# A router with an operand in PSUM and one sum over ties, shared down products right behind product 3, routed ones four chunks behind

## The chip, the cores and the metric

The kernel runs on the 8 cores of one Trainium2 chip. Every core runs the same program on its own inputs; two cores share a sequence and each writes half of its rows. Nothing passes between cores. The metric is the device time of the slowest core in microseconds (us), lower is better.

## What is computed

The model is a chain of blocks over x of 4 x 256 tokens, 256 wide:

```
x = x + 0.5 * moe(layernorm(x))        # first mixture of experts
x = x + rope_attention(layernorm(x))
x = x + 0.5 * moe(layernorm(x))        # second one, same weights
x = x + 0.5 * lora_ffn(layernorm(x))
x = x + landmark_attention(layernorm(x))
x = x + 0.5 * lora_ffn(layernorm(x))
```

The mixture has 16 routed experts of width 176 and a shared one of width 352. Its router is

```
scores = sigmoid(x @ gate_w.T)                    # 16 per token
group  = max of each group of 4 experts; the best 2 groups stay
idx    = top 4 of the scores that stay (ties: the lower index)
w      = scores[idx] / sum(scores[idx])
h1, h3 = x @ W1.T, x @ W3.T                       # per expert
y      = (silu(h1) * h3 * w) @ W2.T, summed; the shared expert has no w
```

## The kernel before, in words

**Mixture.** All hidden units, shared ones first, are cut into CH = 25 chunks of 128. The first SC = 3 are shared, 22 are routed. Each float32 matrix is split in two bf16 parts, high and low, and a product is three bf16 matmuls. "Product c" (`up(c)`, matmuls at L501) is the 12 matmuls of 256 columns that give h1 and h3 of chunk c in one of SLOTS = 4 PSUM banks; "down product c" (`down(c)`, L536) is the 6 matmuls that add its output to psY. Between them lie, for chunk n: `silu(n)` on ScalarE (L453); `gated(n)` on VectorE, silu x h3 (L335 for shared, L337 for routed chunks), which also frees the PSUM bank (`h_free`), so that product n+4 waits for it; for routed chunks `combined(n)` (L342), the product with the router's weights from PSUM (psC); `high(n)` on ScalarE (L462), the bf16 high part; `gated_low(n)` on VectorE (L349), the low part, for which down product n waits.

**Weights.** The first mixture also loads and splits them. SyncE issues one DMA of 384 KB per chunk into 10 staging slots; ScalarE casts it to the high part (`split`, L1331) and GpSimd subtracts for the low part, three operations per chunk (L1317). VectorE does both for chunk 1 (`split_high`, `split_low`). Product c waits for two of GpSimd's three. The second mixture finds the weights split.

**Order.** It is written out by hand. TensorE's loop runs over c: product c, at c = COMB_AT = 8 two transposes that bring the router's result to psC (L555), and from c = LAG = 6 on down product c - LAG; the last six follow behind the loop. VectorE first does the router (`routing`, L376 to L425, small operations of 32 elements on 128 partitions, most of them linked by a semaphore to the one before), with `gated` and `gated_low` of the first chunks put in between by hand, and then for n = 3 to 24: `combined(n)`, `gated_low(n - 1)`, `gated(n + AHEAD)` with AHEAD = 4. ScalarE has `silu(n + AHEAD)`, `high(n)`, one weight split, in the same loop.

**Layer norm.** VectorE takes statistics (L234, L237) and adds eps (L240), GpSimd raises to -0.5 (`ln_pool`, L268), VectorE writes the normalised rows (L248), TensorE transposes them (L285), ScalarE takes the high part (L444), VectorE the float32 copy (L323). In the second mixture the rows come from PSUM, and ScalarE first copies x out of PSUM (`take_x`, L299). `keep_warm` (L275) are matmuls without use, put where TensorE would be idle.

## Time and profile before

| | us |
|---|---|
| median of 3 runs | 206.88 (206.46 to 225.86) |
| the profiled execution | 206.99 |
| its span, slowest core (core 2) | 205.2 |
| spans of the other cores | 203.0 to 204.6 |
| TensorE busy, share of the span | 183.0, 89% |
| VectorE | 140.0, 68% |
| ScalarE | 104.9, 51% |
| GpSimd | 63.6, 31% |

All rows below are of core 2 unless a line says otherwise; times in them are microseconds from the start of its span. Of core 2's span the first mixture takes 0 to 66, rope attention 66 to 102, the second mixture 102 to 158 and the rest 158 to 205. Matmul rows overlap: matmuls of 256 columns start 0.11 apart though each is shown with 0.27. In the chain of waits the last 0.16 of a matmul row is left out at the front, so its times are later by 0.16 than those of the timeline.

### The profile page before, as it was taken

The page shows a single profiled execution, that of the slowest core. Times are in us where ns is not written, and L with a number is a line of the kernel's source. Part 1 is how long each engine was busy: PE and PEld are TensorE (multiplying, and loading weights), DVE is VectorE, ACT ScalarE, POOL GpSimd, SP SyncE. Part 2 cuts the span into 40 slices and gives each one's busy share as a digit, 9 for nine tenths or more (in the row PEclk, how much of TensorE's full clock was granted, in tenths as well). Part 3 has the DMA queues.
Part 4 walks back from the last instruction along what each step waited for, and adds up shares of the span by engine and source line. Part 5 has one row for each costly group of instructions (what it writes and reads, how often), then busy time and mean ns, then how long its engine had stood idle before and what let it go on. Part 6 is the DMA issues. An engine that isn't in the chain of part 4 may idle for free.

```text
span 205.2 us, 4247 instructions; the slowest of 8 cores (203.0 to 205.2 us)
## 1 busy us (share of the span) xinstructions
PE 183.0 (89%) x1597; PEld 139.1 (68%) x1597; DVE 140.0 (68%) x382; ACT 104.9 (51%) x245; POOL 63.6 (31%) x95
## 2 busy tenths in 40 slices
PE   7694699999999999897999999999999988898782
PEld 2372588888886354676649898888886646457540
DVE  1678979766768588998256936554658578978652
ACT  2366929776535168998145424233345103659410
POOL 0579999999960105000010000000000104710010
PEclk9999999999999999999699999999999999999998
DMA  5999977699000000000000000000000000000000
GB/s 104 275 290 335 357 238 170 187 280 308 32 0 3 0 0 2 3 0 3 0 0 5 0 3 0 3 0 0 5 0 0 3 0 0 0 0 3 5 0 26
DMA packets 4772, 13.55 MB, mean 66 GB/s; under 512 B 656, under 2 KB 1296, under 8 KB 4624
## 3 DMA queue, kind: packets, MB, share of 16 engines
q1 hardware_dynamic: 4752, 13.28, 21.8%
q8 instruction: 13, 0.21, 0.4%
q14 instruction: 7, 0.06, 0.1%
HBM read 13.14 MB, written 0.13 MB: 65 GB/s over the span
## 4 chain that ended last, share of the span: by engine, by line
PE 60%; DVE 16%; ACT 8%; POOL 5%; DMA 5%; issue 3%; SPq 2%; DVEq 0%; ACTq 0%
PE pp L501 28%; PE pp L536 14%; DMA scratch<-in_wall 5%; POOL w_lo L1317 5%; ACT scratch L700 3%; PE pp L275 2%; ACT scratch L709 2%; DVE scratch L666 2%; PE pp L821 2%; PE pp L952 2%; DVE nmax L660 1%; PE pp L766 1%; DVE stats L234 1%; PE pp L736 1%; DVE xn L250 1%
## 5 line engine op out<-in xcount | busy, mean ns | idle before, releaser
L501 PE MATMUL pp<-xT_hi,w_hi 128*128 128x256 bf16 x200 | 53.9, 273 | 5.2 <-POOL w_lo L1317 5.0
L501 PE MATMUL pp<-xT_hi,w_lo 128*128 128x256 bf16 x200 | 54.0, 273 | 0.3 <-POOL w_lo L1317 0.3
L501 PE MATMUL pp<-xT_lo,w_hi 128*128 128x256 bf16 x200 | 53.5, 272 | 0.0
L1317 POOL TENSOR_TENSOR w_lo<-scratch,w_hi 128x256 bf16<-128x256 f32 x72 | 50.0, 731 | 2.9 <-ACT w_hi L1331 2.8
L268 POOL TENSOR_TENSOR lnt<-lnt,cf 128x2 f32<-128x2 f32 (+1 forms) x6 | 4.1, 690 | 117.9 <-DVE lnt L240 117.9
L453 ACT ACTIVATE silu<-pp 128x256 f32<-128x256 f32 x50 | 18.8, 381 | 35.0 <-PE pp L501 34.9
L337 DVE TENSOR_TENSOR QKT<-silu,pp 128x256 f32<-128x256 f32 x44 | 18.4, 419 | 22.5 <-ACT silu L453 21.9
L536 PE MATMUL pp<-w_hi,ghi 128*128 128x256 bf16 x100 | 27.2, 272 | 0.8 <-DVE glo L349 0.8
L536 PE MATMUL pp<-w_hi,glo 128*128 128x256 bf16 x100 | 27.2, 272 | 0.0
L536 PE MATMUL pp<-w_lo,ghi 128*128 128x256 bf16 x100 | 27.2, 272 | 0.0
L349 DVE TENSOR_TENSOR glo<-g,ghi 128x256 bf16<-128x256 f32 x50 | 26.7, 535 | 0.4
L462 ACT ACTIVATE ghi<-g 128x256 bf16<-128x256 f32 x50 | 20.5, 411 | 10.4 <-DVE g L342 7.0
L501 PEld LDWEIGHTS pp<-xT_hi,w_hi 128*128 128x128 bf16 x200 | 19.3, 98 | 9.6 <-POOL w_lo L1317 6.0
L1331 ACT ACTIVATE w_hi<-scratch 128x768 bf16<-128x768 f32 x24 | 20.0, 836 | 3.4 <-DMA scratch<-in_wall 3.4
L501 PEld LDWEIGHTS pp<-xT_hi,w_lo 128*128 128x128 bf16 x200 | 19.6, 98 | 2.8 <-POOL w_lo L1317 0.5
L501 PEld LDWEIGHTS pp<-xT_lo,w_hi 128*128 128x128 bf16 x200 | 19.6, 99 | 2.2
L342 DVE TENSOR_TENSOR g<-QKT,pp 128x256 f32<-128x256 f32 x44 | 18.2, 415 | 4.0 <-PE pp L555 4.0
L700 ACT ACTIVATE scratch<-pp,nmax 128x256 f32<-128x256 f32 (+1 forms) x48 | 17.6, 493 | 3.0 <-DVE nmax L660 3.0
L275 PE MATMUL pp<-w_hi 128*128 128x512 bf16 x71 | 18.1, 379 | 0.0
L660 DVE TENSOR_REDUCE nmax<-pp 128x4 f32<-128x1024 f32 (+1 forms) x12 | 12.4, 1040 | 2.8 <-PE pp L766 2.6
L779 PE MATMUL pp<-cf,scratch 128*128 128x128 f32 x80 | 12.0, 278 | 1.6 <-DVE scratch L666 1.5
L666 DVE TENSOR_TENSOR scratch<-pp,scratch 128x512 bf16<-128x512 f32 x20 | 13.0, 684 | 0.4 <-ACT scratch L709 0.2
(186 smaller groups left out, 289.3 us busy)
## 6 DMA issues: line engine op xcount, KB each, us to landing
scratch<-in_wall SPq DMA_DIRECT2D x25, 384.0 KB, 6.7
wm<-in_wmisc SPq DMA_DIRECT2D x1, 2312.0 KB, 14.1
cf<-in_const_f SPq DMA_DIRECT2D x1, 353.0 KB, 6.1
x<-in_x SPq DMA_DIRECT2D x2, 128.0 KB, 3.0
cb<-in_const_bf SPq DMA_DIRECT2D x1, 224.0 KB, 6.9
out<-x_own SPq DMA_DIRECT2D x1, 128.0 KB, 1.7
cf<-in_const_f SPq DMA_DIRECT2D x1, 74.0 KB, 3.7
gate<-in_gate SPq DMA_DIRECT2D x1, 16.0 KB, 4.5
```

Of the source, the lines that this page charges most:

```text
L275: nc.tensor.matmul(ps, src[:, 0:P], src[:, P:P + 512], start=True, stop=True)
L337: nc.vector.tensor_tensor(u_s[n % (2 * SLOTS)], silu_s[n % SLOTS], h3(n), ALU.mult).then_inc(S["h_free"], 1)
L342: nc.vector.tensor_tensor(g_s[n % SLOTS], u_s[n % (2 * SLOTS)], psC, ALU.mult).then_inc(S["g"], 1)
L349: nc.vector.tensor_tensor(glo_s[s], g_s[n % SLOTS], ghi_s[s], ALU.subtract).then_inc(S["glo"], 1)
L453: nc.scalar.activation(silu_s[n % SLOTS], h1(n), ACT.Silu).then_inc(S["silu"], 1)
L462: nc.scalar.activation(ghi_s[n % G_SLOTS], g_s[n % SLOTS], ACT.Copy).then_inc(S["ghi"], 1)
L501: return nc.tensor.matmul((h1(c), h3(c))[m], w[:, at], xs[:, k * SEQ:(k + 1) * SEQ], start=first, stop=last, skip_group_check=(c == 0))
L536: mm = nc.tensor.matmul(psY[q], tile(g[s], q, P), w[:, at], start=(S is moe[1] and c == n == 0), stop=(c == CH - 1 and n == 2), skip_group ...
L666: nc.vector.tensor_tensor(PT_lo[m % 4], psPT[m % 3], PT_hi[m % 4], ALU.subtract).then_inc(S["PT_lo"], 1)
L700: e = nc.scalar.activation(Pr[q][:, (2 * a + c) * nk:(2 * a + c + 1) * nk], psS[q][:, a * 512 + c * nk:a * 512 + (c + 1) * nk], ACT.Exp, b ...
L1317: nc.gpsimd.tensor_tensor(w_lo[:, at], tile(w_stage[c % STAGES], m), w_hi[:, at], ALU.subtract).then_inc(w_lo_done, 1)
L1331: nc.scalar.activation(w_hi[:, c * CW:(c + 1) * CW], w_stage[c % STAGES], ACT.Copy).then_inc(w_hi_done, 1)
```

## The change

- The router: its values go in part to PSUM (psG, names ending in `_ps`), and nearly every operation on two tensors has one there. The group rank is one reduction over two stacked masks. The running sum over ties (four steps, L408) becomes one reduction over overlapping windows of 16, 512 elements per partition. `gated(1)` stands behind it, `gated(2)` and `gated(3)` ahead of the result, and `gated_low(1)`, `gated(4)` and `gated_low(2)` behind it.
- The order in the first mixture: down products 0, 1 and 2 follow products 3, 4 and 5; the result is transposed behind product 6; down product c - 4 follows product c from c = 7 on; AHEAD is 3. The second mixture keeps 4, 8 and 6.
- The start: identity and gate are loaded through ScalarE's queue, ahead of its table load; GpSimd makes the powers -0.5 and 0.5 with two memsets and no longer waits for the constants; x is added to psY ahead of the transposes (L489), and 3 matmuls without use stand there instead; VectorE casts chunk 1 behind the copies of x.
- The second mixture: rows are centred only, and TensorE multiplies them with a diagonal matrix of the roots, made by VectorE in two operations, which transposes and scales at once; `take_x` stands behind the high parts.

The diff, without renames, slices that only follow, and the removed constants:

```diff
+WARM_WEIGHTS = 3
...
-AHEAD = 4
-COMB_AT = 8
-LAG = COMB_AT - SC + 1
+AHEAD = 3, 4
+COMB_AT = 6, 8
+LAG = 4, 6
...
         ident2 = sb("ident2", P)[:, :]
+        root_diagonal = slots("root_diagonal", NT, P)
+        powers = lnt[:, 2 * NT:4 * NT]
...
-            nc.gpsimd.tensor_tensor(rstd[:, 0:n], var_eps[:, 0:n], c_("minus_half")[:, 0:n], ALU.pow).then_inc(ln_root, 1)
+            nc.gpsimd.tensor_tensor(rstd[:, 0:n], var_eps[:, 0:n], powers[:, 0:n], ALU.pow).then_inc(ln_root, 1)
...
+                    part = xn[:, q * D + k * P:q * D + (k + 1) * P]
                     if k == 0:
                         pe.wait_ge(S["xn"], q + 1)
-                    tp = nc.tensor.transpose(tile(psT[k], q, P), xn[:, q * D + k * P:q * D + (k + 1) * P], ident)
+                    if S is moe[1]:
+                        pe.wait_ge(S["xn"], NT + q + 1)
+                        tp = nc.tensor.matmul(tile(psT[k], q, P), part, root_diagonal[q], start=True, stop=True,
+                                              skip_group_check=True)
+                    else:
+                        tp = nc.tensor.transpose(tile(psT[k], q, P), part, ident)
                 tp.then_inc(S["tp"], 1)
...
         def moe_vector(dve, S, src, ready, order=range(NT), split_high=lambda: None, split_low=lambda: None):
-            ln_vector(dve, S, src, ready, order=order)
-            split_high()
+            ln_vector(dve, S, src, ready, order=order, normalise=S is moe[0])
+            if S is moe[1]:
+                root_ready(dve, S)
+                for q in range(NT):
+                    nc.vector.tensor_scalar(root_diagonal[q], ident, root_of(q), None, ALU.mult).then_inc(S["xn"], 1)
 
...
                 nc.vector.tensor_copy(tile(xTf, k, SEQ), moe_psT[k][:, 0:SEQ]).then_inc(S["xtf"], 1)
+            split_high()
...
-            routing(dve, S, gated, gated_low)
+            ahead = AHEAD[moe.index(S)]
+            routing(dve, S, gated, gated_low, ahead)
...
+        def routing(dve, S, gated, gated_low, ahead):
...
-            col = [rsmall[:, k * NT * E:(k + 1) * NT * E] for k in range(6)]
-            gmax, grank = col[0][:, 0:NT * NGRP], col[0][:, NT * NGRP:2 * NT * NGRP]
-            gm3 = gmax.rearrange("p (t g) -> p t g", g=NGRP)
-            link(nc.vector.tensor_reduce(gmax, sc4, axis=AX, op=ALU.max))
+            te = lambda c: c.rearrange("p (t e) -> p t e", e=E)
+            masked, wts, wts_low = (rsmall[:, k * NT * E:(k + 1) * NT * E] for k in range(3))
+            gmax, left = rsmall[:, 3 * NT * E:3 * NT * E + NT * NGRP], rsmall[:, 4 * NT * E:4 * NT * E + NT]
+            gmax_ps, grank_ps, top_ps = (psG[:, 256 + k * 16:256 + k * 16 + n] for k, n in enumerate((NT * NGRP, NT * NGRP, NT * 8)))
+            equal_ps, above_ps, rank_ps, wsum_ps = (psG[:, 320 + k * NT * E:320 + k * NT * E + n]
+                                                    for k, n in enumerate((NT * E, NT * E, NT * E, NT)))
+
+            link.free(nc.vector.tensor_reduce(gmax, sc4, axis=AX, op=ALU.max))
+            link(nc.vector.tensor_reduce(gmax_ps, sc4, axis=AX, op=ALU.max))
             shape = [P, NT, NGRP, NGRP]
-            other, own = gm3.unsqueeze(2).broadcast_to(shape), gm3.unsqueeze(3).broadcast_to(shape)
-            equal_, above_, a = (r[:, 0:NT * NGRP * NGRP].rearrange("p (t e j) -> p t e j", t=NT, j=NGRP) for r in run)
+            other = gmax_ps.rearrange("p (t g) -> p t g", g=NGRP).unsqueeze(2).broadcast_to(shape)
+            own = gmax.rearrange("p (t g) -> p t g", g=NGRP).unsqueeze(3).broadcast_to(shape)
+            equal_ = equal_ps.rearrange("p (t e j) -> p t e j", t=NT, j=NGRP)
+            before_ = run[2][:, 0:2 * NT * NGRP * NGRP].rearrange("p (t e s j) -> p t e s j", t=NT, s=2, j=NGRP)
             lower = c_("lt4").rearrange("p (e j) -> p e j", j=NGRP).unsqueeze(1).broadcast_to(shape)
-            link.free(nc.vector.tensor_tensor(above_, other, own, ALU.is_gt))
-            link(nc.vector.tensor_tensor(equal_, other, own, ALU.is_equal))
-            link(nc.vector.tensor_tensor(a, equal_, lower, ALU.mult))
-            link(nc.vector.tensor_tensor(a, a, above_, ALU.add))
-            link(nc.vector.tensor_reduce(grank, a, axis=AX, op=ALU.add))
-            te = lambda c: c.rearrange("p (t e) -> p t e", e=E)
-            masked, above, equal, wts = col[1], col[2], col[3], col[4]
-            rank4 = grank.rearrange("p (t g) -> p t g", g=NGRP).unsqueeze(3).broadcast_to([P, NT, NGRP, E // NGRP])
+            link.free(nc.vector.tensor_tensor(equal_, other, own, ALU.is_equal))
+            link(nc.vector.tensor_tensor(before_[:, :, :, 0], other, own, ALU.is_gt))
+            link(nc.vector.tensor_tensor(before_[:, :, :, 1], equal_, lower, ALU.mult))
+            link(nc.vector.tensor_reduce(grank_ps.rearrange("p (t g) -> p t g", g=NGRP),
+                                         before_.rearrange("p t e s j -> p t e (s j)"), axis=AX, op=ALU.add))
+            rank4 = grank_ps.rearrange("p (t g) -> p t g", g=NGRP).unsqueeze(3).broadcast_to([P, NT, NGRP, E // NGRP])
             link(nc.vector.scalar_tensor_tensor(masked.rearrange("p (t g e) -> p t g e", g=NGRP, e=E // NGRP), rank4,
                                                 float(TOPG), sc4, ALU.is_lt, ALU.mult))
             gated(0)
-            top = col[5][:, 0:NT * 8]
             for t in range(NT):
-                link.free(nc.vector.max(top[:, 8 * t:8 * t + 8], masked[:, t * E:(t + 1) * E]))
...
+                link.free(nc.vector.max(top_ps[:, 8 * t:8 * t + 8], masked[:, t * E:(t + 1) * E]))
             link.wait()
-            fourth = top.rearrange("p (t k) -> p t k", k=8)[:, :, TOPK - 1:TOPK].broadcast_to([P, NT, E])
-            ties = [r.rearrange("p (t e) -> p t e", t=NT) for r in run[0:2]]
-            for r in ties:
-                link.free(nc.vector.memset(r[:, :, 0:8], 0.0))
-            link.free(nc.vector.tensor_tensor(te(above), te(masked), fourth, ALU.is_gt))
-            link.free(nc.vector.tensor_tensor(te(equal), te(masked), fourth, ALU.is_equal))
-            link(nc.vector.tensor_tensor(ties[0][:, :, 8:], te(masked), fourth, ALU.is_equal))
+            fourth = top_ps.rearrange("p (t k) -> p t k", k=8)[:, :, TOPK - 1:TOPK].broadcast_to([P, NT, E])
+            ties = run[0][:, 0:NT * 2 * E].rearrange("p (t e) -> p t e", t=NT)
+            link.free(nc.vector.memset(ties[:, :, 0:E], 0.0))
+            link.free(nc.vector.tensor_tensor(te(above_ps), te(masked), fourth, ALU.is_gt))
+            link(nc.vector.tensor_tensor(ties[:, :, E:], te(masked), fourth, ALU.is_equal))
             gated_low(0)
-            left, wsum = col[0][:, 0:NT], col[0][:, NT:2 * NT]
-            link.free(nc.vector.tensor_reduce(left, te(above), axis=AX, op=ALU.add))
-            for k in range(4):
-                src, dst = ties[k % 2], ties[(k + 1) % 2]
-                link(nc.vector.tensor_tensor(dst[:, :, 8:], src[:, :, 8:], src[:, :, 8 - 2 ** k:8 + E - 2 ** k], ALU.add))
-                if k % 2:
-                    gated(1 + k // 2)
+            ending_here = ties[:, :, 1:1 + E]
+            ending_here = bass.AP(ending_here.tensor, ending_here.offset, [*ending_here.ap, [1, E]])
+            link.free(nc.vector.tensor_reduce(left, te(above_ps), axis=AX, op=ALU.add))
+            link.free(nc.vector.tensor_reduce(te(rank_ps), ending_here, axis=AX, op=ALU.add))
+            link.wait()
+            gated(1)
             link(nc.vector.tensor_scalar(left, left, -1.0, float(TOPK), ALU.mult, ALU.add))
             for t in range(NT):
-                link.free(nc.vector.scalar_tensor_tensor(tile(wts, t, E), ties[0][:, t, 8:], left[:, t:t + 1],
-                                                         tile(equal, t, E), ALU.is_le, ALU.mult))
+                link.free(nc.vector.scalar_tensor_tensor(tile(wts_low, t, E), tile(rank_ps, t, E), left[:, t:t + 1],
+                                                         ties[:, t, E:], ALU.is_le, ALU.mult))
             link.wait()
-            gated_low(1)
-            link(nc.vector.tensor_tensor(wts, wts, above, ALU.add))
-            link(nc.vector.tensor_tensor(wts, wts, score[:, :], ALU.mult))
+            link(nc.vector.tensor_tensor(equal_ps, wts_low, above_ps, ALU.add))
+            link(nc.vector.tensor_tensor(wts, equal_ps, score[:, :], ALU.mult))
+            gated(2)
+            link(nc.vector.tensor_reduce(wsum_ps, te(wts), axis=AX, op=ALU.add))
+            link(nc.vector.reciprocal(wsum_ps, wsum_ps))
             gated(3)
-            link(nc.vector.tensor_reduce(wsum, te(wts), axis=AX, op=ALU.add))
-            link(nc.vector.reciprocal(wsum, wsum))
-            gated(4)
             shape = [P, NT, E, P // E]
             c4 = comb[:, :].rearrange("p (t e r) -> p t e r", t=NT, r=P // E)
             nc.vector.tensor_tensor(c4, te(wts).unsqueeze(3).broadcast_to(shape),
-                                    wsum.unsqueeze(2).unsqueeze(3).broadcast_to(shape), ALU.mult).then_inc(S["comb"], 1)
+                                    wsum_ps.unsqueeze(2).unsqueeze(3).broadcast_to(shape), ALU.mult).then_inc(S["comb"], 1)
+            gated_low(1)
+            gated(4)
             gated_low(2)
-            for n in range(5, SC + AHEAD):
+            for n in range(5, SC + ahead):
...
+            if S is moe[1]:
+                take_x(act, S, NT, rope, [(tile(x, q), rope_core.psP[q]) for q in range(NT)])
...
-            for n in range(SC + 1, SC + AHEAD):
+            for n in range(SC + 1, SC + ahead):
                 silu(n)
                 split_for(n - 1)
             for n in range(SC, CH):
-                if n + AHEAD < CH:
-                    silu(n + AHEAD)
+                if n + ahead < CH:
+                    silu(n + ahead)
                 high(n)
-                split_for(n + AHEAD - 1)
+                split_for(n + ahead - 1)
...
 
+                for q in range(NT):
+                    pe.wait_ge(ld_x[q], 16)
                 pe.wait_ge(ident2_set, 1)
                 for q in range(NT):
                     nc.tensor.matmul(psY[q], ident2, tile(x, q), start=True, stop=False, skip_group_check=True)
+
+            if S is moe[0]:
+                add_x()
+            ln_tensor(pe, S, moe_psT)
...
             if S is moe[0]:
-                add_x()
+                keep_warm(WARM_WEIGHTS, src=zeros)
...
-                if c == COMB_AT:
+                if S is moe[0] and SC <= c < 2 * SC:
+                    down(c - SC)
+                if c == COMB_AT[moe.index(S)]:
                     pe.wait_ge(S["comb"], 1)
                     for q in range(NT):
                         mm = nc.tensor.transpose(tile(psC, q, P), tile(comb, q, P), ident)
                     mm.then_inc(S["combT"], 1)
-                if c >= LAG:
-                    down(c - LAG)
-            for c in range(CH - LAG, CH):
+                if c >= lag and not (S is moe[0] and c - lag < SC):
+                    down(c - lag)
+            for c in range(CH - lag, CH):
                 down(c)
...
-            sp.dma_start(cf[:, 0:FIRST], cf_in[:, 0:FIRST]).then_inc(ld_ident, 16)
...
-                if c == 0:
-                    sp.dma_start(gate[:, :], gate_in).then_inc(ld_gate, 16)
...
-            pool.wait_ge(ld_ident, 16)
+            nc.gpsimd.memset(powers[:, 0:NT], -0.5).then_inc(made_by_pool, 1)
+            nc.gpsimd.memset(powers[:, NT:2 * NT], 0.5).then_inc(made_by_pool, 1)
+            pool.wait_ge(made_by_pool, 2)
...
+            nc.scalar.dma_start(cf[:, 0:FIRST], cf_in[:, 0:FIRST]).then_inc(ld_ident, 16)
+            nc.scalar.dma_start(gate[:, :], gate_in).then_inc(ld_gate, 16)
```

## Rows read from the trace of the kernel before

**Rows 1.** Spans and granted clock by core

```profile
core 2: 205.2 us, clock 0.988
```

**Rows 2.** Page: the chain that ended last, shares of the span by line

```profile
PE pp L501 28%; PE pp L536 14%; DMA scratch<-in_wall 5%; POOL w_lo L1317 5%; ACT scratch L700 3%; PE pp L275 2%; ACT scratch L709 2%; DVE scratch L666 2%; PE pp L821 2%; PE pp L952 2%; DVE nmax L660 1%; PE pp L766 1%; DVE stats L234 1%; PE pp L736 1%; DVE xn L250 1%
```

**Rows 3.** That chain in order of time: start, us, what

```profile
35.99 1.31 PE pp L501 x12
37.30 0.66 PE pp L536 x6
```

**Rows 4.** Timeline of TensorE, first mixture: start, us, instruction [idle before <-releaser]

```profile
25.79 0.27 PE L501 MATMUL pp<-xT_hi,w_hi 128*128 128x256 bf16 x1 [1.78 <-POOL w_lo L1317]
...
29.06 0.38 PE L555 MATMUL pp<-cf,comb 128*128 128x128 f32 x2
```

**Rows 5.** Timeline of VectorE, first mixture, from the router on

```profile
16.14 0.42 DVE L335 TENSOR_TENSOR g<-silu,pp 128x256 f32<-128x256 f32 x1 [0.39 <-ACT silu L453]
...
17.11 0.70 DVE L401 TENSOR_TENSOR rsmall<-rsmall 128x32 f32<-128x32 f32 x1
...
25.23 0.42 DVE L337 TENSOR_TENSOR QKT<-silu,pp 128x256 f32<-128x256 f32 x1
...
29.48 0.42 DVE L342 TENSOR_TENSOR g<-QKT,pp 128x256 f32<-128x256 f32 x1 [0.69 <-PE pp L555]
```

**Rows 6.** Timeline of VectorE, the same router in the second mixture

```profile
111.12 0.42 DVE L335 TENSOR_TENSOR g<-silu,pp 128x256 f32<-128x256 f32 x1 [0.35 <-ACT silu L453]
...
111.88 0.18 DVE L401 TENSOR_TENSOR rsmall<-rsmall 128x32 f32<-128x32 f32 x1
...
112.20 0.42 DVE L349 TENSOR_TENSOR glo<-g,ghi 128x256 bf16<-128x256 f32 x1
```

**Rows 7.** Timeline of VectorE, third stage: a reduction over 256 elements

```profile
164.75 0.40 DVE L1234 TENSOR_REDUCE lsmall<-ltmp 128x16 f32<-128x256 f32 x1
```

**Rows 8.** Timeline of ScalarE, first mixture

```profile
14.92 0.84 ACT L1331 ACTIVATE w_hi<-scratch 128x768 bf16<-128x768 f32 x1 [0.79 <-DMA scratch<-in_wall]
15.67 0.64 ACT L453 ACTIVATE silu<-pp 128x256 f32<-128x256 f32 x2
```

**Rows 9.** Timeline of VectorE, end of the first mixture

```profile
58.08 0.95 DVE L349 TENSOR_TENSOR glo<-g,ghi 128x256 bf16<-128x256 f32 x1
...
61.34 0.42 DVE L337 TENSOR_TENSOR QKT<-silu,pp 128x256 f32<-128x256 f32 x1 [0.88 <-ACT silu L453]
...
62.01 0.42 DVE L349 TENSOR_TENSOR glo<-g,ghi 128x256 bf16<-128x256 f32 x1
```

**Rows 10.** Timeline of TensorE, end of the first mixture

```profile
60.72 0.27 PE L536 MATMUL pp<-w_hi,ghi 128*128 128x256 bf16 x1
...
62.57 0.27 PE L536 MATMUL pp<-w_hi,ghi 128*128 128x256 bf16 x1 [0.38 <-DVE glo L349]
...
65.77 0.27 PE L536 MATMUL pp<-w_hi,glo 128*128 128x256 bf16 x1
```

**Rows 11.** Line L349 from 30 to 59: duration ns min/median/max, first and last start

```profile
L349 DVE TENSOR_TENSOR glo<-g,ghi x16: 418/740/947, 30.5 to 58.1; 128x256 bf16<-128x256 f32 x16
```

**Rows 12.** Timeline of GpSimd: chunks 4 to 24

```profile
15.84 43.72 POOL L1317 TENSOR_TENSOR w_lo<-scratch,w_hi 128x256 bf16<-128x256 f32 x63 [0.59 <-ACT w_hi L1331]
```

**Rows 13.** Timeline of SyncE: the two issues that move

```profile
1.63 0.42 SPq L1294 DMA_DIRECT2D cf<-in_const_f  x1
...
2.57 0.43 SPq L1301 DMA_DIRECT2D gate<-in_gate  x1
```

**Rows 14.** Timelines of TensorE, VectorE and GpSimd at the second mixture's layer norm

```profile
104.33 0.72 POOL L268 TENSOR_TENSOR lnt<-lnt,cf 128x2 f32<-128x2 f32 x1 [23.82 <-DVE lnt L240]
...
105.09 0.99 DVE L248 TENSOR_SCALAR xn<-pp,mv,lnt 128x256 f32<-128x256 f32 x2 [0.84 <-POOL lnt L268]
...
107.11 0.39 PE L501 MATMUL pp<-xT_hi,w_hi 128*128 128x256 bf16 x2 [0.20 <-ACT xT_hi L444]
```

**Rows 15.** Timeline of VectorE, fourth stage: ones times root, twice

```profile
170.94 0.47 DVE L1021 TENSOR_SCALAR ones_root<-cf,lnt 128x128 f32<-128x128 f32 x2
```

More of the change, by code:

```diff
@@ L356, in moe_vector @@
                     gated_low(n - 1)
-                if n + AHEAD < CH:
-                    gated(n + AHEAD)
+                if n + ahead < CH:
+                    gated(n + ahead)
             gated_low(CH - 1)
@@ L436, in moe_scalar @@
                 nc.scalar.activation(ident2, ident, ACT.Copy, scale=2.0).then_inc(ident2_set, 1)
-            else:
-                take_x(act, S, NT, rope, [(tile(x, q), rope_core.psP[q]) for q in range(NT)])
             split(range(0, 1))
@@ L1390, in constants @@
     put(f, CF, "ones", np.ones(P))
-    put(f, CF, "minus_half", [-0.5] * NT)
-    put(f, CF, "half", [0.5] * NT)
     for name, n in (("lt4", NGRP), ("lt8", LE)):
```

20 lines of the change are left out of this document (10 added, 10 removed).

## Prediction

> **What bounds the kernel now.** I first took the spans by core: core 2 is the slowest with 205.2 us at nearly full clock [rows 1], so neither the throttle nor one odd core explains the time. The page's chain by line then shows where it lies: the products (L501) and down products (L536) carry 42% of it [rows 2], nearly all in the two mixtures. The chain in order of time shows their beat in the steady part of both: 1.31 for a product, 0.66 for a down product, 1.97 a chunk, with TensorE never waiting [rows 3]. In the second mixture that holds from the first product to the last, so a quicker router there is worth nothing. What can be won or lost lies in the first mixture, at its opening, where TensorE does wait, and at its end.
>
> The timeline names GpSimd for the wait ahead of product 7, which starts at 25.79 [rows 4]. I read it otherwise. Product 7 reuses the PSUM bank that `gated(3)` frees, and `gated(3)` runs from 25.23 to 25.65 [rows 5]; 0.14 later the product starts. The weights of chunk 7 were long there: GpSimd works without a pause from 15.84 at 43.72 / 63 = 0.694 an operation, 2.08 a chunk [rows 12], which puts chunk 7 at 24.2. So the router, which holds back `gated(1)` to `gated(3)`, bounds the opening. It is slow there for another reason than its work: the same operation on two SBUF tensors takes 0.70 in the first mixture [rows 5] and 0.18 in the second [rows 6], where GpSimd is idle. `gated_low`, also on two SBUF tensors, takes 0.42 alone [rows 6] and 0.42 to 0.95, median 0.74, beside GpSimd [rows 11]; `gated`, with one operand in PSUM, takes 0.42 in either [rows 5, 6]. I call the duration of a `gated_low` D.
>
> **The new opening.** ScalarE sets its start: it casts chunk 4 at 14.92, when the DMA has landed, and `silu(0)` follows at 15.67 [rows 8]. `gated(0)` at 16.14 had waited for it [rows 5], so the router's faster first six operations gain nothing on this core. From `gated(0)` to `gated_low(0)` the undisturbed router takes 1.08 [rows 6]; one operation of 0.1 falls away, so `gated_low(0)` starts at 17.12. With D = 0.74 the next one issues 0.66 later, at 17.78. The window reduction is not in the trace. 256 elements take 0.40 [rows 7] and 32 take 0.18 [rows 6], about 1 ns an element, so 512 take 0.65 (bounds 0.40 and 0.80, twice the row); with the reduction of 0.1 ahead and a link of 0.03 it ends at 18.56. Then, at 0.34 from one `gated` to the next operation and about 0.2 for each small one: `gated(1)` to 18.90, four steps (two of them in pairs, 1.06) to 19.96, `gated(2)` to 20.30, sum and reciprocal 0.42 and `gated(3)` to 21.06, the result to 21.40. Small operations with an operand in PSUM stand in no row beside GpSimd; I price them by the undisturbed 0.18, because `gated` and `combined` of 256 columns are not stretched, with 0.70 as the other end.
>
> Behind the result comes `gated_low(1)`: 21.40 + D + 0.14 = 22.28. But down product 1 now stands in front of product 5 on TensorE, with every later product queued behind it. So TensorE waits from about 19.9, when product 4 is over (down product 0 waits for `gated_low(0)`, to 18.0), until 22.28. From there: down product 1 and product 5 to 24.25, down product 2 and product 6 to 26.21, the transposes 0.22, product 7 to 27.74. `combined(3)` starts 0.42 behind the start of the transposes [rows 4, 5], 26.63; `gated(6)` and `combined(4)` stand ahead of `gated_low(3)`, 27.63, and down product 3 can start at 27.63 + 0.74 + 0.14 = 28.51. With product 8 TensorE stands at 30.48. Before, it stood at 29.94 with the same work less one down product of 0.66 (29.06 + 0.22 + 0.66 [rows 4]). The new opening is ahead by only 0.12.
>
> **The steady part.** Let E be the time when product n + 3 is issued. At the end of the kernel before's loop E = 60.72 [rows 10], `gated` starts at 61.34 and `gated_low` at 62.01 with D = 0.42 [rows 9], and TensorE takes it at 62.57 [rows 10]: E + 1.43 + D. Before, that down product had two products' time more. With AHEAD 3 and a distance of 4, `gated_low(n)` stands behind `gated(n + 3)`, and down product n is wanted at E + 1.97. It is in time only for D up to 0.54, and the median is 0.74. Where it is late, two chunks take 1.43 + D + 0.66 + 1.31 = 3.40 + D, so a chunk takes 2.07. There is a pull to that value: if TensorE's loop is quicker than GpSimd's 2.08, VectorE comes earlier in each GpSimd operation and D grows; if slower, D falls. Balance is at D = 0.76. From E(9) = 32.44 thirteen chunks at 2.07 give 59.4, where GpSimd ends (15.84 + 43.72 = 59.56 [rows 12]); the last two go at 1.97: E(24) = 63.3, against 60.72 with two down products fewer done.
>
> **The end.** Before: from E, 1.85 to the first down product that VectorE paces, five of them at 0.66, the last issued by 65.88 [rows 10], E + 5.16. With AHEAD 3 there are four behind the same 1.85: E + 4.50 = 67.8. The first mixture is 1.9 longer.
>
> **The rest.** The second mixture's layer norm: centring (0.99 for two [rows 14]) moves into the time in which GpSimd works (104.33 to 105.05 [rows 14]), which itself starts some 0.4 later behind the first centring; the two diagonals take 0.47 [rows 15]. That puts the transposes level or 0.1 earlier, and ScalarE takes the high part without `take_x` ahead of it. I take 0.25 off the first product at 107.11 [rows 14]; bounds 0 and 0.5. DMAs: two issues of 0.42 and 0.43 [rows 13] leave SyncE's queue, so chunks 1 on are issued 0.9 earlier, but their bytes still go through the same DMA engines; I take 0.2, bounds 0 and 0.9. They go ahead of ScalarE's first table load, whose cover is the wait for x; uncovered they would cost 0.9. The three idle matmuls, the memsets, the earlier addition of x and the later cast of chunk 1 cost nothing: the wait of ScalarE for chunk 4 lies behind them.
>
> The Trainium skill, *SBUF — State Buffer*, "Who interferes with whom", has VectorE with two SBUF inputs and a reading GpSimd exclude one another for a whole instruction. By that a `gated_low` could wait for all of a GpSimd operation, D up to 0.42 + 0.69 = 1.11, and a chunk would take 2.26; the trace agrees with the exclusion but shows 0.95 at most [rows 11].
>
> **Sum.** +1.9 - 0.25 - 0.2 = +1.45 on the profiled 206.99 gives 208.4. The median of the runs is 0.1 lower: 208.3.
>
> **Rivals.**
> *Pair in time (faster).* If `gated_low` falls between GpSimd operations, D stays at 0.42. The opening gains 3 x 0.32 = 0.96, E(8) = 29.5, and no later stall comes: E(24) = 29.5 + 16 x 1.965 = 61.0, end 65.5, 0.4 earlier than before. With the rest, 206.1; with the DMAs' whole 0.9, 205.4. It decides at D = 0.54. For it: half of the kernel's own cycle lies low. Against: the median, and the pull.
> *Worst lock (slower).* D at 0.95: a chunk takes 2.17, 13 x 0.1 = 1.3 more, the opening 0.6 more: 210.3. With 0.05 for each of 14 PSUM operations, 211.
> *The PSUM operand does not help.* Then six operations between `gated(0)` and the result keep 0.6 to 0.7 in place of 0.18, some 2.7 more ahead of down product 1: 211. Against it stand the `gated` rows.
>
> **How the numbers follow.** Forecast 0.52 (207.3 to 209.4), pair in time 0.30 (205 to 207.3), worst lock 0.11, no help 0.05, something else 0.02. Two percent, about what a measurement tells from no change, is 4.1 us: under 202.7 nothing leads (0.02), over 211.0 only the tails of the last rivals (0.06), within 0.92. The range 205.6 to 209.9 leaves out the far tails of both signs.
>
> **What would show it.** Right: a wait of over 2 us ahead of the second down product; in the loop a wait ahead of most down products, a beat near 2.07 until GpSimd ends and 1.97 after; `gated_low` near 0.75 each; the statistics of rope attention at 67 to 68 instead of 65.75. Router operations near 0.2. Wrong: a beat of 1.97 throughout, or the second down product before 21.5.

## The result, and the profile after

The changed kernel takes 209.88 us (median of 4 runs, 209.32 to 211.13) against 206.88 for the kernel before on the same chip: the ratio is 1.0148, 95% interval 1.0104 to 1.0193. It is slower, by 3.0 us where 1.4 had been forecast; by 2% it counts as no change. Later series put before at 207.3 to 207.7 (medians of 10 to 19 runs) and the changed kernel at 209.92, with the ratio 1.0116 (1.0079 to 1.0154), so the change costs 2.3 us there. Of the first 3.0 some 0.4 to 0.8 lies in a low median of before.

Lines of the page: busy time by engine, the granted clock in 40 slices, the chain by line, and two groups of instructions:

```profile
span 208.0 us, 4247 instructions; the slowest of 8 cores (204.3 to 208.0 us)
PE 187.8 (90%) x1597; PEld 140.7 (68%) x1604; DVE 135.5 (65%) x374; ACT 105.0 (51%) x245; POOL 63.9 (31%) x97
...
PEclk9978999999999999999999999999999999888886
...
PE pp L523 29%; PE pp L558 15%; DMA scratch<-in_wall 3%; ACT scratch L724 3%; PE pp L278 3%; ACT scratch L733 3%; PE pp L845 2%; PE pp L976 2%; DVE scratch L690 2%; PE pp L790 1%; PE pp L760 1%; PE pp L803 1%; DVE xn L253 1%; DVE stats L237 1%; PE pp L1291 1%
...
L1340 POOL TENSOR_TENSOR w_lo<-scratch,w_hi 128x256 bf16<-128x256 f32 x72 | 50.1, 732 | 3.5 <-ACT w_hi L1354 3.5
L558 PE MATMUL pp<-w_hi,ghi 128*128 128x256 bf16 x100 | 27.2, 272 | 2.9 <-DVE glo L362 2.9
```

VectorE works 4.5 us less than before (135.5 against 140.0) and the kernel is slower. The products (L523) and down products (L558) have 29% and 15% of the chain, 28% and 14% in [rows 2], now with waits of down products for `gated_low` (L362). The slowest core is now core 6; the profiled execution took 209.75.

To see where the time went, each core's span is cut at the first aggregate (L237 before, L240 after) of every layer norm. Medians over the 8 cores of one execution each, in us, worked out from the VectorE timelines of both kernels:

| stage | before | after |
|---|---|---|
| start to the end of the first mixture | 66.2 | 67.8 |
| rope attention | 35.78 | 35.78 |
| second mixture | 55.58 | 55.94 |
| the two stages behind it | 9.61, 27.14 | 9.61, 27.14 |
| the last | 9.08 | 9.45 |

The sum is 1.6 + 0.36 + 0.37 = 2.3 on a median core. The first row is where the argument of the forecast lay; the third and the last had been forecast at -0.25 and 0. How well do these figures repeat? A second execution of the changed kernel has 68.6, 35.8, 55.94, 9.6, 27.15 and 9.24. The second mixture repeats to 0.01, and so does the loop of the first one: from `silu(8)` to `silu(24)` it takes 33.05 on the median core of either. What differs is the opening, with `silu(8)` at 29.8 and 30.6. So an end of the first mixture read from a single execution is uncertain by some 0.8. `silu(0)` itself starts at a median of 14.7 before and 15.3 after; on core 2, where it starts at 15.67 and 15.73, the first mixture is 1.54 longer.

**The opening, core 2.** VectorE's timeline, which answers to [rows 5]:

```profile
16.19 0.42 DVE L348 TENSOR_TENSOR g<-silu,pp 128x256 f32<-128x256 f32 x1 [1.18 <-ACT silu L470]
...
16.86 0.18 DVE L417 TENSOR_TENSOR pp<-rsmall,pp 128x32 f32<-128x32 f32 x1
...
17.17 0.58 DVE L362 TENSOR_TENSOR glo<-g,ghi 128x256 bf16<-128x256 f32 x1
...
17.77 0.68 DVE L423 TENSOR_REDUCE pp<-run 128x32 f32<-128x512 f32 x1
18.48 0.42 DVE L348 TENSOR_TENSOR g<-silu,pp 128x256 f32<-128x256 f32 x1
...
19.42 0.20 DVE L431 TENSOR_TENSOR pp<-rsmall,pp 128x32 f32<-128x32 f32 x1
19.88 0.42 DVE L348 TENSOR_TENSOR g<-silu,pp 128x256 f32<-128x256 f32 x1
...
20.99 0.41 DVE L439 TENSOR_TENSOR comb<-rsmall,pp 128x256 f32<-128x256 f32 x1
21.32 0.42 DVE L362 TENSOR_TENSOR glo<-g,ghi 128x256 bf16<-128x256 f32 x1
```

and the chain behind it:

```profile
21.40 0.35 DVE glo L362
21.75 0.14 issue
21.88 0.82 PE pp L558 x6
```

Operations with one operand in PSUM take 0.18 to 0.20 beside the working GpSimd, where the one on two SBUF tensors in [rows 5] took 0.70. But the result is not what TensorE waits for now. It waits for the `gated_low(1)` behind it, at 21.32, and down product 1 starts at 21.88, after TensorE has stood still for 1.87.

**The steady part.** The chain in order of time, core 6 (lines of the middle and of the end), and GpSimd's timeline on core 2; they answer to [rows 3] and [rows 12]:

```profile
45.73 1.31 PE pp L523 x12
47.04 0.76 PE pp L558 x6
...
59.46 0.76 PE pp L558 x6
...
61.53 0.66 PE pp L558 x6
```

```profile
11.63 47.75 POOL L1340 TENSOR_TENSOR w_lo<-scratch,w_hi 128x256 bf16<-128x256 f32 x69 [0.58 <-ACT w_hi L1354]
```

A product still takes 1.31, but each down product 0.76 and not 0.66: TensorE stands still for 0.10 in every chunk, 2.07 in place of 1.97. At 11.63 + 47.75 = 59.4 GpSimd is through on core 2 (59.8 on core 6), and the next down product takes 0.66 again on either. The line of `gated_low` on core 2 between 30 and 59 shows the lock, beside [rows 11] (418, 740 and 947 ns, scattered); columns: least, median and largest duration in ns, first and last start:

```profile
L362 DVE TENSOR_TENSOR glo<-g,ghi x14: 740/752/871, 31.2 to 58.1; 128x256 bf16<-128x256 f32 x14
```

None of the 14 is short any more. The forecast's balance was at 0.76.

**The second layer norm, core 0.** Timelines of all engines in the changed kernel:

```profile
103.98 0.48 DVE L329 TENSOR_SCALAR root_diagonal<-cf,lnt 128x128 f32<-128x128 f32 x2 [0.46 <-POOL lnt L271]
104.42 1.13 PE L291 MATMUL pp<-root_diagonal,xn 128*128 128x128 f32 x8 [0.25 <-DVE root_diagonal L329]
...
105.60 0.38 PE L523 MATMUL pp<-xT_hi,w_hi 128*128 128x256 bf16 x2
...
106.54 0.39 PE L523 MATMUL pp<-xT_hi,w_hi 128*128 128x256 bf16 x2 [0.34 <-ACT xT_hi L459]
```

The product with the diagonal is 8 matmul records in 1.13. The stage's first aggregate is at 102.30, so the second half of product 0 starts 4.24 behind it.

### The profile page after: what moved, and what is told of

Read it like the earlier page. It is cut to its first block, busy times and chain, and to the rows that moved or that the text cites. A ratio compares the mean times of both kernels' runs of the same rounds, so it can differ in the third digit from the quotient of the medians.

```text
span 208.0 us, 4247 instructions; the slowest of 8 cores (204.3 to 208.0 us)
## 1 busy us (share of the span) xinstructions
PE 187.8 (90%) x1597; PEld 140.7 (68%) x1604; DVE 135.5 (65%) x374; ACT 105.0 (51%) x245; POOL 63.9 (31%) x97
## 4 chain that ended last, share of the span: by engine, by line
PE 64%; DVE 16%; ACT 9%; issue 5%; DMA 3%; SPq 0%; POOL 0%; DVEq 0%; ACTq 0%
PE pp L523 29%; PE pp L558 15%; DMA scratch<-in_wall 3%; ACT scratch L724 3%; PE pp L278 3%; ACT scratch L733 3%; PE pp L845 2%; PE pp L976 2%; DVE scratch L690 2%; PE pp L790 1%; PE pp L760 1%; PE pp L803 1%; DVE xn L253 1%; DVE stats L237 1%; PE pp L1291 1%
## 5 line engine op out<-in xcount | busy, mean ns | idle before, releaser
L523 PE MATMUL pp<-xT_hi,w_hi 128*128 128x256 bf16 x200 | 54.6, 276 | 2.5 <-ACT xT_hi L459 1.6
L523 PE MATMUL pp<-xT_hi,w_lo 128*128 128x256 bf16 x200 | 54.8, 276 | 0.4 <-POOL w_lo L1340 0.3
L523 PE MATMUL pp<-xT_lo,w_hi 128*128 128x256 bf16 x200 | 54.2, 276 | 0.0
L271 POOL TENSOR_TENSOR lnt<-lnt 128x2 f32<-128x2 f32 (+1 forms) x6 | 4.1, 688 | 118.9 <-DVE lnt L243 118.9
L558 PE MATMUL pp<-w_hi,ghi 128*128 128x256 bf16 x100 | 27.2, 272 | 2.9 <-DVE glo L362 2.9
L558 PE MATMUL pp<-w_hi,glo 128*128 128x256 bf16 x100 | 27.2, 272 | 0.0
L558 PE MATMUL pp<-w_lo,ghi 128*128 128x256 bf16 x100 | 27.2, 272 | 0.0
L362 DVE TENSOR_TENSOR glo<-g,ghi 128x256 bf16<-128x256 f32 x50 | 26.4, 527 | 0.5
L523 PEld LDWEIGHTS pp<-xT_hi,w_hi 128*128 128x128 bf16 x200 | 19.6, 99 | 6.2 <-ACT xT_hi L459 2.6
L523 PEld LDWEIGHTS pp<-xT_hi,w_lo 128*128 128x128 bf16 x200 | 19.8, 99 | 3.4 <-POOL w_lo L1340 0.9
L523 PEld LDWEIGHTS pp<-xT_lo,w_hi 128*128 128x128 bf16 x200 | 19.8, 100 | 2.5
L278 PE MATMUL pp<-w_hi 128*128 128x512 bf16 x64 | 17.3, 390 | 0.5 <-issue 0.2
L558 PEld LDWEIGHTS pp<-w_hi,ghi 128*128 128x128 bf16 x100 | 9.7, 97 | 8.2 <-issue 6.1
L803 PE MATMUL pp<-cf,scratch 128*128 128x128 f32 x80 | 12.7, 291 | 1.2 <-DVE scratch L690 1.0
```

The source lines that it names most:

```text
L278: nc.tensor.matmul(ps, src[:, 0:P], src[:, P:P + 512], start=True, stop=True)
L362: nc.vector.tensor_tensor(glo_s[s], g_s[n % SLOTS], ghi_s[s], ALU.subtract).then_inc(S["glo"], 1)
L523: return nc.tensor.matmul((h1(c), h3(c))[m], w[:, at], xs[:, k * SEQ:(k + 1) * SEQ], start=first, stop=last, skip_group_check=(c == 0))
L558: mm = nc.tensor.matmul(psY[q], tile(g[s], q, P), w[:, at], start=(S is moe[1] and c == n == 0), stop=(c == CH - 1 and n == 2), skip_group ...
L803: mm = nc.tensor.transpose(psPT[m % 3][:, c * P:(c + 1) * P], Pr[j % 2][:, at:at + P], ident)
```

## Experiments

Each experiment is the changed kernel with one edit, unless said otherwise. "End" is the first aggregate of rope attention, the median over the 8 cores of one execution: 66.2 before, 67.8 and 68.6 in two executions of the changed kernel.

### Five chunks behind

```diff
-LAG = 4, 6
+LAG = 5, 6
```

> The changed kernel with routed down products of the first mixture five chunks behind instead of four; nothing else differs. Theory A (a down product four behind waits for its gated_low, and VectorE falls into step with GpSimd): the beat goes from 2.07 to 1.97 a chunk, silu(24) comes 1 to 1.7 us earlier, and the statistics of rope attention start 1.0 to 1.7 us earlier than in the changed kernel. Rival B (the loss sits in the opening and in the second mixture, and the beat is GpSimd's own pace): the beat stays at 2.07 and the time moves by less than 0.3 us.

206.48 us (6 runs), ratio to before 0.9938 (0.9901 to 0.9975); the end is 65.75, 2.05 earlier than with a distance of four (2.9 against the second execution), more than the 1.0 to 1.7 expected. The loop from `silu(8)` to `silu(24)`, which repeats better, takes 31.5 in place of 33.05 on the median core. That one number turns the slower kernel into one that is faster than before by 0.6%. The chain of core 0, then of core 2, in the same stretch:

```profile
43.05 0.66 PE pp L558 x6
43.71 1.31 PE pp L523 x12
45.02 0.66 PE pp L558 x6
45.67 1.31 PE pp L523 x12
```

```profile
42.34 0.66 PE pp L558 x6
43.00 1.42 PE pp L523 x12
44.41 0.66 PE pp L558 x6
...
45.10 1.48 PE pp L523 x12
```

No down product waits on either core. On core 2 TensorE has caught up with GpSimd, and it is the product that takes 1.42, since it needs the chunk's low weights; the beat is 2.08 again, but from another cause and at an earlier place: the end is bounded by GpSimd's pace and not by a delay behind it. So the rival's beat is there on such cores, and still the loss is gone. `silu(9)` to `silu(20)` come at 1.97 on five cores, at 2.02 to 2.09 on three. `gated_low` on core 2:

```profile
L362 DVE TENSOR_TENSOR glo<-g,ghi x14: 417/420/954, 31.0 to 58.2; 128x256 bf16<-128x256 f32 x14
```

### GpSimd writes and reads nothing

```diff
-                    nc.gpsimd.tensor_tensor(w_lo[:, at], tile(w_stage[c % STAGES], m), w_hi[:, at],
-                                            ALU.subtract).then_inc(w_lo_done, 1)
+                    nc.gpsimd.memset(w_lo[:, at], 0.0).then_inc(w_lo_done, 1)
```

> The changed kernel with GpSimd's subtractions, which read SBUF, replaced by memsets of the low part of the weights: the low part is zero for all chunks but one. Semaphores and order stay. Theory A (GpSimd's reading subtraction stretches gated_low from 0.42 to about 0.76): every gated_low takes 0.42 and the beat falls to 1.97 a chunk at the same distance of four. Rival B (gated_low is late for the chain through ScalarE, whatever GpSimd does): the beat stays above 2.0.

207.18 us (one run), the end at 66.6. This kernel leaves out the low part of the weights for all chunks but one, so its result is less exact. The distance is still four. `gated_low` on core 2, its chain, and GpSimd:

```profile
L362 DVE TENSOR_TENSOR glo<-g,ghi x15: 416/418/419, 31.0 to 58.6; 128x256 bf16<-128x256 f32 x15
```

```profile
42.37 1.31 PE pp L523 x12
43.67 0.66 PE pp L558 x6
44.33 1.31 PE pp L523 x12
45.64 0.66 PE pp L558 x6
```

```profile
39.29 0.82 POOL L1340 MEMSET w_lo<- 128x256 bf16 x3 [1.15 <-ACT w_hi L1353]
```

Every `gated_low` takes 0.42 and the beat is 1.97 at a distance of four. GpSimd still writes the same tiles; what is gone is its reading, and with it more than half of its busy time (0.31 an operation in place of 0.73), and this run can't part the two. Together the two experiments show the mechanism from both sides: give the down product one chunk more, or take the reader away, and the 0.10 goes.

### The order of before

```diff
-AHEAD = 3, 4
+AHEAD = 4, 4
-LAG = 4, 6
+LAG = 6, 6
```

> The changed kernel with the routed part of the first mixture in the order of before: VectorE gates four chunks ahead (AHEAD 4) and down products run six chunks behind (LAG 6); shared down products still right behind product 3, router, layer norm and DMAs as changed. Theory A (the distance of four is what costs): the loss of the first mixture is gone, the first statistics of rope attention come at a median of 65.7 over the cores, as with a distance of five, and the time is 206.5 to 207.0. Rival (the early shared down products, which every later product stands behind, cost too): the end of the first mixture stays between 66.5 and 67.8, and the time at 208 or more.

207.26 us (10 runs), ratio 1.0000 (0.9979 to 1.0021), the end at 65.9. `gated_low` is as long as in the changed kernel, 734 ns at the median on core 2, and costs nothing at this distance. The time lies above the 206.5 to 207.0 expected. The shared down products are still early here, so the early three are not what loses; the rival is out.

### The new router alone, in the kernel before

The edit is the function `routing` of the change in the kernel before, with the order of `gated` and `gated_low` that stands in it; all else is as before.

> The kernel before with only the new router, and its order of gated and gated_low (1, 2 and 3 ahead of the result); distances 4, 8 and 6 as before. Theory A (the router holds back the opening through gated(1) to gated(3)): product 7 starts 1.5 to 2.5 us earlier than at 25.8, and the first mixture ends 0.5 to 1.0 us earlier, where the weights of the last chunks set the end. Rival B (the waits named for GpSimd are truly its own): product 7 stays within 0.3 us and the end does not move.

206.65 us (6 runs), ratio 0.9937 (0.9899 to 0.9975), the end at 66.2 as before. On core 2 the silu of product 7 starts at 24.83, against 27.30 in the kernel before: 2.5 earlier (1.8 at the median over the cores). That bears out the forecast's reading that the router, and not the GpSimd that the timeline names, held product 7 back. The loop then runs at GpSimd's pace and the end does not move. The median time moved by more than any stage of the one profiled execution does; where that comes from I leave open.

### The old router in the changed kernel

The reverse: `routing` of before (running sums, all operands in SBUF) with everything else as changed. The order of `gated` and `gated_low` inside `routing` comes with it: `gated_low(1)` stands ahead of the router's last additions, `gated(4)` ahead of the result.

> The changed kernel with the router of before (running sums over ties, all operands in SBUF); order, layer norm and DMAs as changed. Theory A (operands in PSUM spare the router the exclusion by GpSimd, and the early down products need it): router operations in the first mixture cost 0.6 to 0.7 each again, gated_low(1) comes some 2 us later, down product 1 with it, the loop then still runs at 2.07 until GpSimd ends and 1.97 behind it: the first mixture ends 1.5 to 2.5 later than the changed kernel's 67.8, the time is 211 to 212. Rival (the loop is set by GpSimd's pace whatever the opening does, as when the new router was put into the kernel before and its end did not move): the end stays at 67.8 and the time at 209.5 to 210.

214.34 us (one run), the end at 72.6: 4.8 later than 67.8 (4.0 than 68.6), more than the 1.5 to 2.5 expected. The chain of core 2, and below it the granted clock of core 2 by stretch (the number ahead of the DMA share):

```profile
22.64 0.85 DVE glo L362
...
23.63 1.44 PE pp L556 x6
25.07 2.56 PE pp L521 x12
```

```profile
20.00:23.60 3.60, 0.54 (x5) 0.24 (x4) 3.46 (x8) 3.42 (x7) 3.60 (x7) 0.86 1.03 337
23.60:29.20 5.60, 5.44 (x25) 3.60 (x26) 4.00 (x9) 1.11 (x2) 4.08 (x7) 0.50 0.85 255
```

```profile
28.86 1.93 POOL L1338 TENSOR_TENSOR w_lo<-scratch,w_hi 128x256 bf16<-128x256 f32 x3 [1.52 <-ACT w_hi L1352]
32.60 29.09 POOL L1338 TENSOR_TENSOR w_lo<-scratch,w_hi 128x256 bf16<-128x256 f32 x42 [1.81 <-ACT w_hi L1352]
```

The router holds `gated_low(1)` until 22.64, 1.3 later than 21.32. Three things follow that an account of VectorE alone leaves out. TensorE had stood still for 3.08 and goes on at a granted 0.50, the level of 1.2 GHz: a product takes 2.56 in place of 1.31. The 5.6 us of that stretch hold 2.8 us of work at the full clock, an estimate from its two lines, so more than half of the loss is the clock's. The casts on ScalarE stand in its queue behind the silus of the late products, and so GpSimd stands still for 1.52 and 1.81. With that its end moves from 59.4 to 32.60 + 29.09 = 61.7, and the lock at 2.07 lasts longer. The early shared down products lean on the fast router: with them it is worth 4 to 5 us, in the order of before nothing at the end of the mixture.

### `gated_low(1)` ahead of the result

```diff
+            gated_low(1)
             link(nc.vector.tensor_tensor(equal_ps, wts_low, above_ps, ALU.add))
...
-            gated_low(1)
             gated(4)
```

> The changed kernel with gated_low(1) back ahead of the router's last additions; the distances stay 3, 6 and 4. Theory A (down product 1, which now stands ahead of product 5, waits for it): the second down product starts 1.3 to 1.8 us earlier, silu(5) and silu(6) come that much earlier, the router's result 0.3 to 0.8 us later. Because the beat of 2.07 behind it stays, the first mixture ends 0.5 to 1.5 us earlier. Rival B (the wait is the router's, not that operation's): nothing moves by more than 0.3 us.

209.91 us (one run), the end at 67.7. The chain of core 4:

```profile
18.97 0.42 DVE glo L362
...
22.08 0.65 DVE glo L362
...
22.87 0.82 PE pp L558 x6
```

Down product 1 has its operand at 19.4; the wait went on to down product 2, whose `gated_low(2)` still stands behind the result, at 22.08. The wait behind the router moved by one. The end is 0.1 earlier than in one execution of the changed kernel and 0.9 earlier than in the other, so whether the opening gained the 0.5 to 1.5 expected is not shown.

### The DMAs back on SyncE's queue

```diff
+            sp.dma_start(cf[:, 0:FIRST], cf_in[:, 0:FIRST]).then_inc(ld_ident, 16)
...
+                if c == 0:
+                    sp.dma_start(gate[:, :], gate_in).then_inc(ld_gate, 16)
...
-            nc.scalar.dma_start(cf[:, 0:FIRST], cf_in[:, 0:FIRST]).then_inc(ld_ident, 16)
-            nc.scalar.dma_start(gate[:, :], gate_in).then_inc(ld_gate, 16)
```

> The changed kernel with the two loads of identity and gate on SyncE's queue again, in their old places. Theory A (the bytes pass the same DMA engines, whatever queue issues them): the median over the cores of the start of silu(0) and of the first mixture's end moves by less than 0.3 us. Rival B (the earlier issue of the weights counts): both come 0.5 to 0.9 us later. Rival C (the small packets of gate and identity now delay the first weights): both come earlier.

209.28 us (one run), the end at 67.5. `silu(0)` starts at a median of 15.1 over the cores, with the DMAs moved at 15.3; between the cores of one execution it varies by more (14.1 to 15.7 in the changed kernel). No gain of the move can be seen, and no loss; with one execution each, 0.3 us either way would not be seen.

### Transposes in the second layer norm

```diff
-            ln_vector(dve, S, src, ready, order=order, normalise=S is moe[0])
+            ln_vector(dve, S, src, ready, order=order, normalise=True)
...
-                        tp = nc.tensor.matmul(tile(psT[k], q, P), part, root_diagonal[q], start=True, stop=True,
+                    tp = nc.tensor.transpose(tile(psT[k], q, P), part, ident)
```

> The changed kernel with the second mixture's layer norm as before: normalised rows and plain transposes, no diagonal; take_x stays behind the high parts. Theory A: the real float32 products with a diagonal take two passes each (8 matmul rows in 1.13 us against 4 in 1.00 with a wait in it) and hold back the second half of the first product; without them the stretch from the second mixture's first aggregate to that of the next stage goes from 55.94 to 55.3 to 55.6 us, so 0.4 to 0.6 us less. Rival B (moving take_x costs it, or the clock): the stretch stays at 55.9.

208.71 us (10 runs), ratio 1.0052 (1.0026 to 1.0077). That is 1.2 below the changed kernel; the stage accounts for 0.36 of it, and the rest is not traced. The second mixture takes 55.58 on every core, as in the kernel before; with the diagonal it takes 55.94 on every core of every kernel that has it. On core 0, first aggregate at 103.65:

```profile
104.94 0.99 DVE L251 TENSOR_SCALAR xn<-pp,mv,lnt 128x256 f32<-128x256 f32 x2 [0.84 <-POOL lnt L271]
...
105.54 1.00 PE L289 MATMUL pp<-cf,xn 128*128 128x128 f32 x4
...
106.80 0.39 PE L514 MATMUL pp<-xT_hi,w_hi 128*128 128x256 bf16 x2
...
107.53 0.39 PE L514 MATMUL pp<-xT_hi,w_hi 128*128 128x256 bf16 x2
```

Product 0 starts 3.15 behind the aggregate and its second half 3.88; with the diagonal 3.30 and 4.24. Two things make that up. With the diagonal GpSimd's root stands behind the first centring: the matmuls start 2.12 behind the aggregate, the transposes 1.89. And they are 8 records in 1.13 in place of 4 in 1.00. The second half is 0.36 later, which is the whole difference of the stage. Since `take_x` stands at its new place in both, its move gained nothing in sum either: the stage is 55.58 with it moved and 55.58 in the kernel before.

### Both kernels again

> The changed kernel itself, unchanged, beside the kernel before in five rounds. Theory A (the change costs what the stages show: 1.0 to 1.8 us in the first mixture and 0.36 in the second): 1.4 to 2.1 us over the kernel before, a ratio of 1.007 to 1.010. Rival B (the change also makes the clock fall more often on the slowest core): 3 us, a ratio of 1.014 or more.

The changed kernel unedited: 209.92 (6 runs) against 207.67, ratio 1.0116 (1.0079 to 1.0154). The 2.3 us lie between the two theories, and the interval holds both ratios, so it decides for neither. In its profile the end is at 68.6, 2.4 later than before, beyond Theory A's 1.8; the second mixture takes 55.94 and the last stage 9.24.

### Put together

Distance five, `gated_low(1)` ahead of the result, and the transposes; and the same with `gated_low(2)` ahead of the result too.

> The changed kernel with routed down products five behind in the first mixture, gated_low(1) back ahead of the result, and the second mixture's layer norm by plain transposes. Theory A: first mixture 1.2 to 2.2 us shorter than in the changed kernel and then bound by GpSimd's 2.08 a chunk, second mixture 0.36 shorter: 1 to 1.5 us faster than the kernel before, ratio 0.993 to 0.995. Rival B (parts do not add up, since GpSimd already sets the end of the first mixture at a distance of five): no faster than the kernel with a distance of five alone by more than the 0.36 of the second mixture.

> The changed kernel with down products five chunks behind, the transposes of before in the second layer norm, and both gated_low(1) and gated_low(2) ahead of the router's result. Theory A: the opening was moved from the wait at down product 1 to one at down product 2 when only gated_low(1) stood ahead; with both ahead down product 2 follows product 5 with no wait and product 6 comes some 1 us earlier, but the pace of GpSimd (2.08 a chunk) sets the end: the first mixture ends at 65.5 to 65.7 and the time is 206.4 to 206.8. Rival (the opening sets the end): it ends 0.7 to 1 earlier, 64.8, and the time is 205.6 to 206.

206.71 us (11 runs), ratio 0.9949 (0.9920 to 0.9978), with the end at 65.7; and 206.28 us (10 runs), ratio 0.9952 (0.9932 to 0.9973), with the end at 65.85. Both are faster than both kernels, by 0.5% against before. Neither can be told from a distance of five alone (ratio 0.9938), so what the other edits add is not shown in the time. The second run shows why no more is to be had at the opening: on core 2 the silus of products 6 to 9 come at 24.63, 26.36, 27.66 and 29.43, with no chunk over 2 us, and the end is where it was, because from 36 on that core runs at 2.07 on GpSimd's heels. Core 0 runs at 1.97 throughout and ends no earlier, at 66.3.

## Why the forecast was right or wrong

In short: 1.4 us of loss had been forecast and 3.0 were measured. The step that failed is the layer norm of the second mixture, put at a gain of 0.25 because the product with the diagonal was priced like the transposes that it replaces; it costs 0.36. The 0.2 of gain for the DMAs did not show either. The mechanism in the first mixture was right. The time lies inside the range, at its upper edge and above the forecast's own 207.3 to 209.4, where the rival of the worst lock had been put at 210.3. But that rival's condition, `gated_low` at 0.95, is not met (0.752), so it is luck that the range holds the time.

**Right: where it would be lost, and how.** The middle of the first mixture was to run at 2.07 a chunk until GpSimd ends and at 1.97 behind it, with `gated_low` near 0.76. It does, with a median of 0.752, and a distance of five or a GpSimd that doesn't read undoes it. By the chain core 2 ends product 24 at 63.11 - 0.16 = 62.95, forecast 63.3. The first statistics start at 67.29, forecast 67 to 68:

```profile
67.29 0.77 DVE stats L237 x2
```

On core 2 the end of the first mixture is 1.54 later than before, on the median core 1.6, forecast 1.9; in the second execution the median is 2.4 later. So the size of this term is borne out only within some 0.8.

**Right with a size off: the opening.** The router to the result was forecast within some 0.1 throughout (`gated_low(0)` 17.12, measured 17.17; the window reduction 0.65 and 0.68; the result's end 21.40 and 20.99 + 0.41 = 21.40). The term too large was `gated_low(1)` at D = 0.74: it took 0.42, so down product 1 started at 21.88 and not at 22.28, and product 8 ended at 30.03 - 0.16 = 29.87, not 30.48 (`gated_low(3)`, too, took 0.53 and not 0.74). The longest wait ahead of a down product was 1.9, not over 2. This accounts for the 0.3 to 0.4 by which the first mixture was put too long for this execution. The rival that the PSUM operand doesn't help is out, by the rows of 0.18 to 0.20 and by the old router's run.

**Wrong: the second mixture's layer norm, -0.25, measured +0.36.** The step asked when the transposes start and counted them at the same price. They start 0.23 later than the transposes, not level or 0.1 earlier; the product with the diagonal isn't the same work (8 records, 1.13, against 4, 1.00); and what is paid for is the second half of product 0, not its first matmul. The bounds were 0 and 0.5 of gain; a loss was given no room, though the trace of before had no row of such a product. That is 0.6 of the miss.

**Wrong: the DMAs, -0.2.** No run shows a gain; the value lies near the lower bound, 0. Earlier issue of chunks whose bytes pass the same DMA engines brought nothing that the spread of `silu(0)` would show.

**Not in the sum: the last stage.** It is 0.37 longer in the first profile of the changed kernel (9.45 against 9.08), 0.16 longer in the second one (9.24), and 9.07 to 9.28 in most of the experiments, with and without the diagonal. No edit goes with it. Of the 0.37, 0.23 lie behind the issue of the output's DMA (2.35 to the end of the span, against 2.12); what makes them is open.

So on a median core: +1.45 forecast, + 0.6 + 0.2 + 0.4 for the three, - 0.3 for the opening, gives 2.35, and the stages of that execution sum to 2.3. The sum closes for one pair of executions; with the second one the first mixture alone would be 0.8 longer. The remaining 0.7 up to 3.0 is not in the median core. The low median of before (206.88, later 207.3 to 207.7) can cover it.

**One thing that the sum never held: which core is slowest.** Nearly every slowest core in these profiles carries one stretch of lower clock. Windows of the last long stage in the changed kernel, of core 0 and core 6 (the granted clock is the number ahead of the DMA share):

```profile
169.50:198.00 28.50, 24.44 (x248) 16.36 (x250) 21.02 (x58) 16.52 (x41) 6.61 (x11) 1.00 0.01 1
```

```profile
169.50:198.00 28.50, 25.72 (x242) 16.54 (x244) 21.36 (x60) 15.83 (x38) 6.75 (x11) 0.86 0.00 1
```

That stage takes 27.14 on core 0, 28.87 on core 2 and 28.43 on core 6. In the kernel before the slowest core, core 2, had its dip in rope attention instead: 37.25 against 35.78. I had taken that core's clock as nearly full and said that no odd core explains the time; with 0.988 over the whole span it hid 1.47 us. In 11 of 13 profiles the slowest core has such a dip, in rope attention or in the stage at the end, of 1.3 to 1.7. It is in both kernels, so it may leave the difference nearly alone (no run measures that), but it makes the slowest core of one execution a poor base for a sum of tenths.

## What to carry to other kernels

How far a consumer runs behind its producer is a margin against the producer's slow case, not its mean: here a distance of four covered an operation of 0.42, and by the forecast's sum would cover one of up to 0.54; one of 0.75 cost 0.10 in each of 14 chunks, while a distance of five covered it. Two loops that delay one another can settle into a fixed phase: in this kernel the median of a scattered duration became its value once a wait coupled them. A step whose row the trace of before doesn't have gets a bound on the side of loss too, above all where one operation takes the work of two; and it is costed at the operation that the next stage waits for last. Before a stage is compared to tenths between two kernels, one of them is profiled twice: the same kernel ended its first mixture at 67.8 and at 68.6.

## What had not been expected of the hardware

- VectorE's wait for GpSimd stayed below a whole instruction. GpSimd's operations start 0.69 apart and are shown with 0.73 at the mean, but of the some 2400 `gated_low` of the first mixture in twelve profiles none took more than 0.99, that is 0.57 over its own 0.42. The Trainium skill, *SBUF — State Buffer*, "Who interferes with whom", has an operation of two SBUF inputs block only against a GpSimd operation that reads SBUF, and whoever comes first keep the ports; the memset run agrees with the first (416 to 419 ns beside working memsets). A wait for a whole operation, 1.11 by the second, is in none of these rows.
- GpSimd does not get slower by the lock: its subtraction is shown with 732 ns at the mean on the page of the changed kernel and with 731 on that of before, and on core 2 they start 47.75 / 69 = 0.692 apart, before 0.694 [rows 12].
- Stretches of lower TensorE clock that cost a core 1.3 to 1.7 us come at the same stages (rope attention and the stage from 169 on) but on other cores in each execution. Why, no run here settles.
- A wait of 3.08 on TensorE was followed by 5.6 us at the lower of its two levels (granted clock 0.50), with products of 2.56 in place of 1.31; one of 1.9 on core 2 of the changed kernel was not, and its products took 1.31 at once.
